# Message passing on a graph: a biased product kept in PSUM, and sorting slots in three regions with adjacent rows

### What does this kernel compute?

```python
C = 0.5 * (jnp.cos(edge_length * PI / CUTOFF) + 1.0)
C = C * (edge_length <= CUTOFF) * (edge_length >= 0.0)
h = z
for l in range(L):
    W = ssp(edge_attr @ mlp_w1[l] + mlp_b1[l]) @ mlp_w2[l] + mlp_b2[l]   # ssp(x) = softplus(x) - log 2
    W = W * C[:, None]
    xf = h @ conv_w1[l]
    msg = xf[src] * W
    agg = jax.ops.segment_sum(msg, dst, num_segments=N)
    x2 = agg @ conv_w2[l] + conv_b2[l]
    h = h + (ssp(x2) @ lin_w[l] + lin_b[l])
# output: layernorm(x + h)
```

### What does the change do?

Four things are done. (1) For a gathered unit, VectorE writes the sum with b2 back into PSUM (`p_w`) instead of into SBUF (`w_edge`) and reads it there for the product; TensorE's next product into that bank waits for the message instead of the bias. (2) Slots live in three regions that the windows use in turn. Each region is zeroed once, not once per window; from the fourth window on, the scatter waits until the window that used the region three windows before has been read back. Stale rows are masked: a slot's cutoff is multiplied by `held`, which is 1 where a record was written in this window. (3) The rows of a unit are numbered so that the four (for spills three) rows of one partition are adjacent: `back` is loaded as 128 runs of 1664 bytes instead of 512 of 416. (4) Turning, copies, one-hots and stores of the spill unit act on three tiles instead of four.

```diff
-    slots = wins * slot_units * UNIT
-    slot_rows = nc.dram_tensor("slot_rows", [slots, REC], F32, kind="Internal").ap()
+    slot_rows = nc.dram_tensor("slot_rows", [REGIONS * slot_units * UNIT, REC], F32, kind="Internal").ap()
...
-                if i == 2 and w + 1 < wins:
-                    prep_order.append(("zero", w + 1))
+                if w == 0 and i % 3 == 1 and i // 3 + 1 < REGIONS:
+                    prep_order.append(("zero", i // 3 + 1))
...
             def zero_slots(w):
                 rows = slot_rows[w * slot_units * UNIT:(w + 1) * slot_units * UNIT, :]
-                if w >= 2:
-                    sp.wait_ge(slots_zeroed[w % 2], 16 * ZERO_PARTS * (w // 2))
...
-                    sp.dma_start(back[n % BACK_BUFS][:, :, :],
-                                 slot_rows[n * UNIT:(n + 1) * UNIT, :].rearrange("(t p) c -> p t c", p=P)
+                    first = (w % REGIONS * slot_units + i) * UNIT
+                    sp.dma_start(back[n % BACK_BUFS][:, 0:tiles_in(i), :].rearrange("p t c -> p (t c)"),
+                                 slot_rows[first:first + tiles_in(i) * TILE, :].rearrange("(p t) c -> p (t c)", t=tiles_in(i))
...
             for n, (w, i) in enumerate(sort_units):
                 if i == 0:
-                    wait_alone(pool, "pool", slots_zeroed[w % 2], 16 * ZERO_PARTS * (w // 2 + 1))
+                    if w < REGIONS:
+                        wait_alone(pool, "pool", slots_zeroed[w], 16 * ZERO_PARTS)
+                    else:
+                        wait_alone(pool, "pool", back_turned, (w - REGIONS + 1) * slot_units)
+                        wait_alone(pool, "pool", hots_made, (w - REGIONS + 1) * slot_units)
...
             def rank_pairs(w):
+                stepped(nc.vector.tensor_reduce(four_no[:, :], at_least[:, :, UNIT_TILES:src_blocks:UNIT_TILES], AX.X, ALU.add))
...
             def rank_spilled(w):
+                stepped(nc.vector.tensor_scalar(held[:, w, 0:src_blocks], p_near[:, held_at], row_no[:, :], None, ALU.is_gt))
...
             def rank_slots(w):
                 stepped(nc.vector.scalar_tensor_tensor(
-                    out=slot_f[:, :], in0=block_no[:, :], scalar=float(TILE), in1=rank_of[:, :], op0=ALU.mult, op1=ALU.add))
+                    out=slot_f[:, :], in0=rank_of[:, :], scalar=float(UNIT_TILES), in1=block_no[:, :], op0=ALU.mult, op1=ALU.add))
+                stepped(nc.vector.scalar_tensor_tensor(
+                    out=slot_f[:, :], in0=four_no[:, :], scalar=float(UNIT - UNIT_TILES), in1=slot_f[:, :],
+                    op0=ALU.mult, op1=ALU.add))
...
+                stepped(nc.vector.tensor_scalar(held[:, w, src_blocks:], slot_at[:, :], p_near[:, src_blocks + 1:src_blocks + 2],
+                                                None, ALU.is_lt))
...
                     dve.wait_ge(back_loaded[j], 16 * (n // BACK_BUFS + 1))
+                    c = cut_held[n % 2]
+                    some, at = tiles_in(i), i * UNIT_TILES
+                    nc.vector.tensor_tensor(c[:, 0:some], back[j][:, 0:some, CUT], held[:, w, at:at + some],
+                                            ALU.mult).then_inc(cut_masked, 1)
...
-                    for t in range(UNIT_TILES):
+                    dve.wait_ge(cut_masked, n + 1)
+                    for t in range(some):
                         last = nc.vector.tensor_scalar(hots_new[k][:, t, :], node_no[:, :], back[j][:, t, REL:REL + 1],
-                                                       back[j][:, t, CUT:CUT + 1], ALU.is_equal, ALU.mult)
+                                                       c[:, t:t + 1], ALU.is_equal, ALU.mult)
...
+            def weights_of(s, u):
+                return w_edge[s] if is_sorted(u) else p_w[s]
             def near():
                 def bias_w(m, p, u):
...
                     nc.vector.tensor_tensor(
-                        w_edge[turn(p, u)][:, 0:width(u)].rearrange("p (t f) -> p t f", f=P),
-                        p_w[turn(p, u)][:, 0:width(u)].rearrange("p (t f) -> p t f", f=P),
+                        weights_of(s, u)[:, 0:width(u)].rearrange("p (t f) -> p t f", f=P),
+                        p_w[s][:, 0:width(u)].rearrange("p (t f) -> p t f", f=P),
                         b2_all[:, bass.ds(2 * m + p, 1), :].to_broadcast([P, tiles_at(u), P]), ALU.add).then_inc(w_biased, 1)
...
-                    nc.vector.tensor_tensor(msg[turn(p, u)][:, cols], w_edge[turn(p, u)][:, cols], x[:, cols], ALU.mult
-                                            ).then_inc(msg_done, 1)
+                    nc.vector.tensor_tensor(msg[s][:, 0:width(u)], weights_of(s, u)[:, 0:width(u)], x[:, 0:width(u)],
+                                            ALU.mult).then_inc(msg_done, 1)
...
             def sums(n):
                 pe.wait_ge(sums_ready, n + 1)
-                nc.tensor.matmul(p_near[:, 0:src_blocks], below[:, :], block_sum_b[:, :], start=True, stop=True
+                nc.tensor.matmul(p_near[:, 0:src_blocks], below[:, :], block_sum_b[:, :], start=True, stop=True)
+                nc.tensor.matmul(p_near[:, held_at], ones_b[:, :], block_sum_b[:, :], start=True, stop=True
                                  ).then_inc(sums_spread, 1)
...
                 def edge_w(m, p, u):
-                    pe.wait_ge(w_biased, freed(m, p, u, 2))
+                    pe.wait_ge(msg_done, freed(m, p, u, 2))
```

More of the change, by code:

```diff
@@ L51 @@
 ZERO_PARTS = 4
+REGIONS = 3
 SLOT_BUFS = 4
@@ L82, in gnn_resnorm @@
     assert groups * GROUP == nodes and layers % 2 == 0 and 2 * wins * slot_units % SLOT_BUFS == 0 and groups % 2 == 0 and halves <= BANK
-    assert src_blocks * TILE == SORTED * UNIT and SPILL == 1 and wins % 2 == 0
+    assert src_blocks * TILE == SORTED * UNIT and SPILL == 1 and wins > REGIONS and wins % 2 == 0
     steps = []
@@ L239, in gnn_resnorm @@
             block_no = early("block_no", [P, wt])
+            four_no = early("four_no", [P, wt])
+            slot_at = early("slot_at", [P, SPILL_TILES])
+            held = early("held", [P, wins, src_blocks + SPILL_TILES])
+            cut_held = [early(f"cut_held{j}", [P, UNIT_TILES]) for j in range(2)]
             pairs = early("pairs", [P, wt, wt], BF16)
@@ L318, in gnn_resnorm @@
         rel_ready = sem("rel_ready")
-        slots_zeroed = [sem(f"slots_zeroed{i}") for i in range(2)]
+        slots_zeroed = [sem(f"slots_zeroed{i}") for i in range(REGIONS)]
+        cut_masked = sem("cut_masked")
         rec_loaded = [sem(f"rec_loaded{j}") for j in range(LOAD_BUFS)]
@@ L553, in gnn_resnorm @@
             assert [q for kind, q in prep_order if kind == what] == list(range(those)), what
+        held_at = slice(2 * src_blocks, 3 * src_blocks)
         def picks_before(q):
@@ L580, in zero_slots @@
                     sp.dma_start(rows[part * some:(part + 1) * some, :].rearrange("(p r) c -> p (r c)", p=P), zeros[:, :]
-                                 ).then_inc(slots_zeroed[w % 2], 16)
+                                 ).then_inc(slots_zeroed[w], 16)
             sp.wait_ge(zeros_ready, 1)
@@ L606, in _ @@
                     sp.wait_ge(hots_made, n + 1)
-                    sp.dma_start(slot_hots[n], hots_new[n % HOTS_BUFS][:, :, :].rearrange("p t c -> p (t c)")
+                    some = tiles_in(slot_list[n][1])
+                    sp.dma_start(slot_hots[n, :, 0:some * SPAN], hots_new[n % HOTS_BUFS][:, 0:some, :].rearrange("p t c -> p (t c)")
                                  ).then_inc(hots_out[n % HOTS_BUFS], 16)
@@ L611, in _ @@
                     sp.wait_ge(turned_copied, n + 1)
-                    sp.dma_start(slot_attr[n], turned[n % TURNED_BUFS][META:REC, :]).then_inc(attr_out[n % TURNED_BUFS], 16)
+                    sp.dma_start(slot_attr[n, :, 0:tiles_in(i) * TILE], turned[n % TURNED_BUFS][META:REC, 0:tiles_in(i) * TILE]).then_inc(attr_out[n % TURNED_BUFS], 16)
                     if i < SORTED:
@@ L849, in _ @@
                     act.wait_ge(back_turned, n + 1)
-                    nc.scalar.copy(lo_row[n % TURNED_BUFS][:, :], p_back[n % 2][LO:LO + 1, :])
-                    nc.scalar.copy(turned[n % TURNED_BUFS][0:REC, :], p_back[n % 2][0:REC, :]).then_inc(turned_copied, 1)
+                    cols = slice(0, tiles_in(slot_list[n][1]) * TILE)
+                    nc.scalar.copy(lo_row[n % TURNED_BUFS][:, cols], p_back[n % 2][LO:LO + 1, cols])
+                    nc.scalar.copy(turned[n % TURNED_BUFS][0:REC, cols], p_back[n % 2][0:REC, cols]).then_inc(turned_copied, 1)
                 if what == "load":
@@ L969, in _ @@
             real = halves * UNIT_TILES
+            for t in range(SPILL_TILES):
+                stepped(nc.vector.tensor_scalar(slot_at[:, t:t + 1], row_no[:, :], float(SPILL_TILES), float(t), ALU.mult, ALU.add))
             dve.wait_ge(dst_loaded, 16)
@@ L1064, in rank_slots @@
                 stepped(nc.vector.scalar_tensor_tensor(
-                    out=slot_no[:, w, :], in0=slot_f[:, :], scalar=float(w * slot_units * UNIT), in1=slot_d[:, :],
```

(31 more changed lines are left out.)

### What does the profiler show before the change?

How to read it: one execution, slowest core, us unless ns; L and a number is a source line. 1 busy time by engine, 2 the same in 40 slices (tenths; PEclk the granted TensorE clock), 3 DMA queues, 4 the chain that set the end, 5 groups by cost and what they waited for, 6 DMA issues and landing times. The chain is left out here.

```text
span 7269.4 us, 212313 instructions
## 1 busy us (share of the span) xinstructions
PE 6367.2 (88%) x74697; PEld 4966.3 (68%) x74697; DVE 5102.8 (70%) x9045; ACT 4347.5 (60%) x7015; POOL 5157.6 (71%) x5220
## 2 busy tenths in 40 slices
PE   2433349999999999989999899999899999899997
PEld 1222227777777777777777677777677777677775
DVE  7665646777767777767777677777677777677776
ACT  1222226666666666656666666666566666566665
POOL 5555637777767777767777677777677777677774
PEclk7555559999999999999999999999999999999998
DMA  6888877777767777767777676777677776677765
GB/s 187 244 241 248 251 218 213 212 210 213 213 187 208 211 210 212 213 181 210 213 212 213 184 208 204 213 213 211 179 213 210 211 212 206 188 213 211 213 211 183
DMA packets 1062383, 1526.85 MB, mean 210 GB/s; under 512 B 253657, under 2 KB 617629, under 8 KB 1061013
## 3 DMA queue, kind: packets, MB, share of 16 engines
q1 hardware_dynamic: 844054, 1131.96, 50.2%
q0 software_dynamic: 166528, 334.50, 17.8%
q10 hardware_dynamic: 50750, 46.60, 2.1%
HBM read 1299.55 MB, written 215.52 MB: 208 GB/s over the span
## 5 line engine op out<-in xcount | busy, mean ns | idle before, releaser
L795 POOL DMA_INDIRECT xg<-xf_rows,src_all x4392 | 4308.5, 981 | 1553.6 <-issue 1383.0
L1466 PEld LDWEIGHTS p_w<-w_sb,ssp 128*128 128x128 f32 x16008 | 2117.2, 192 | 960.6 <-issue 840.5
L1457 PE MATMUL p_lin<-attr_sb,w_sb 101*128 101x512 f32 (+1 forms) x4048 | 2152.9, 613 | 72.7 <-DVE ssp L1202 27.9
L873 ACT ACTIVATE x_act<-p_lin 128x512 f32<-128x512 f32 (+1 forms) x2024 | 1197.4, 592 | 1668.7 <-PE p_lin L1457 1649.0
L1466 PE MATMUL p_w<-w_sb,ssp 128*128 128x128 f32 x16008 | 2125.5, 275 | 0.0
L1193 DVE TENSOR_TENSOR w_edge<-p_w,b_all 128x512 f32<-128x512 f32 (+1 forms) x2022 | 1379.3, 682 | 590.8 <-PE p_w L1466 519.3
L877 ACT ACTIVATE x_act<-x_act,half_col 128x512 f32<-128x512 f32 (+1 forms) x2024 | 1452.3, 718 | 71.1 <-issue 5.4
L1202 DVE SCALAR_TENSOR_TENSOR ssp<-p_lin,x_act 128x512 f32<-128x512 f32 (+1 forms) x2023 | 1375.2, 680 | 24.4 <-ACT x_act L877 14.8
L875 ACT ACTIVATE x_act<-x_act 128x512 f32<-128x512 f32 (+1 forms) x2024 | 1267.6, 626 | 64.1
L1502 PE MATMUL p_win<-slot_hot,msg 128*128 128x168 f32 x7224 | 1186.5, 307 | 8.9 <-DMA slot_hot<-slot_hots 4.9
L1502 PEld LDWEIGHTS p_win<-slot_hot,msg 128*128 128x128 f32 x7224 | 1049.3, 191 | 10.1 <-DMA slot_hot<-slot_hots 5.1
(11 more groups left out here) (147 smaller groups left out, 2438.2 us busy)
## 6 DMA issues: line engine op xcount, KB each, us to landing
slot_hot<-slot_hots SPq DMA_DIRECT2D x844, 336.0 KB
attr_sb<-attr_t SPq DMA_DIRECT2D x1101, 200.0 KB
attr_sb<-slot_attr SPq DMA_DIRECT2D x843, 200.0 KB
pick<-slot_pick SPq DMA_DIRECT2D x844, 125.0 KB
onehot<-near_hot SPq DMA_DIRECT2D x1102, 64.0 KB
xg<-xf_rows,src_all POOLq DMA_INDIRECT x4392
slot_hots<-hots_new SPq DMA_DIRECT2D x154, 336.0 KB, 9.0
slot_rows<-zeros SPq DMA_DIRECT2D x56, 572.0 KB, 7.2
```

What stands on the lines that cost most here:

```text
L795: nc.gpsimd.indirect_dma_start(out=xg[g % XG_BUFS][:, t * P:(t + 1) * P], out_offset=None, in_=xf_rows[p], in_offset=bass.IndirectOffsetOn ...
L873: nc.scalar.activation(x, p_lin[s][:, 0:width(u)], ACT.Abs).then_inc(abs_done, 1)
L1457: nc.tensor.matmul(p_lin[s][:, 0:width(u)], w1[w], attr_sb[j][0:lin_rows, 0:width(u)], start=True, stop=True).then_inc(lin_done, 1)
L1466: mm = nc.tensor.matmul(p_w[s][:, cols], ssp[s][:, cols], w2[p], start=True, stop=True)
```

### How fast was the old version?

| | before |
|---|---|
| median of 3 runs | 7259.71 us (7258.52 to 7260.85) |
| profiled execution | 7271.28 us, its span 7269.4 us |
| TensorE busy | 6367.2 us (88%) |
| VectorE busy | 5102.8 us (70%) |
| ScalarE busy | 4347.5 us (60%) |
| GpSimd busy | 5157.6 us (71%) |
| HBM read, written | 1299.55 MB, 215.52 MB |
| granted TensorE clock, mean | 0.919 |

### Faster or slower?

Faster: a run takes 1.5% less time than it did.

The changed kernel takes 7149.42 us (median of 4 runs, 7142.73 to 7159.41) against 7260.28 us before (7258.52 to 7262.55): ratio 0.9848, 95% interval 0.9831 to 0.9865, that is 111 us less.

What follows compares the result with a forecast made beforehand. It took the layers as bound by TensorE and the sorting stage by transfers. About 165 us of scaled transfer savings, limited by GpSimd's scatter, became 140 us off the stage with layers unchanged: 7120 us, range 7060 to 7190.

Steps and rivals of the forecast that it cites:

- The sign: Whole kernel: faster, given a chance of 0.94; within 0.2% 0.03, slower 0.03.
- three terms: Sorting stage: zeroing about 65 us and loads of back 65 us saved; layers: within 15 us of no change.
- the zeroing that is gone: Sorting stage: 44 of 56 zeroing transfers, 25 MB, go; 84 us at q1's rate, put at about 65.
- The adjacent rows: Sorting stage: 154 loads of back in one run of 1664 bytes per partition instead of four of 416 save 65 us.
- the split of the queue's time: q1, sorting stage: zeroes and stores at 2.9 us per MB leave 140 us for 26 MB of back, instead of 75.
- the two terms: Sorting stage: savings on zeroes and on loads of back, scaled from 800 to the stage's length, about 165 us.
- The layers: Layers, bound by TensorE: keeping the biased product of gathered units in PSUM stays within 15 us of no change.
- nothing is removed: Layers, VectorE: bias takes 682 ns and both product forms 685 and 687 ns, so moving edge weights saves no work.
- The path to GpSimd's scatter: Sorting stage: scatter, 587 us busy and 409 idle, limits the gain; faster transfers can give back its 250 us waiting for records.
- VectorE's added steps: Sorting stage: some 200 added VectorE steps of about 0.2 us fit into its idle time.
- The way to the other side: Layers: VectorE's bias and product take some 120 ns longer on 1182 units, TensorE waits, end at 7320 us; slower 0.03.

### Why was the prediction right, and where its steps were wrong?

**The time.** 7120 us was predicted, with a range of 7060 to 7190; 7149 was measured, 111 us less than before. The sign and the range held, but two of the three terms were wrong, in opposite directions, and that the total lies in the range is luck. The prediction took 140 us off the sorting stage and nothing off the layers. The stage gave 64 us by medians (the full change against the kernel with the PSUM edit alone); with unchanged layers, as predicted, that would have been about 7196 us, outside the range.

**The main cause: the zeroing that is gone.** The prediction gave the 44 zeroing transfers of 572 KB that fall away 65 us of transfer time. With those transfers put back into the changed kernel, aimed at a scratch tensor, it took 7217.97 us instead of 7149.42: 68.5 us. That is the larger part of the 111 us, and the size of this term was right. The signs of it were in the profile: in each 200 us from 200 to 1000 us the DMA engines were busy 79 to 84% of the time, TensorE and ScalarE under half of it, and one queue took 61.4% of the engines' time.

What the zeroes occupied is less clear. Every transfer on that queue is issued by SyncE, in order, and SyncE had little time left. Its rows in the timeline from 200 to 1000 us add up to 761 of 800 us before the change, 60 of them for 40 zeroing transfers, and to 668 us after it. An issue of zeroes took 0.42 us at the least and 1.2 us at the median (shortest, median and longest in ns):

```profile
L580 SPq DMA_DIRECT2D slot_rows<-zeros x56: 421/1205/3660, 18.9 to 889.5; - x56
```

Putting the zeroes back returns their bytes and their issues at once, so whether the engines' time or SyncE's is what came back stays open. With them back SyncE's rows add up to 721 us only, in a stage as long as the old one, which speaks against SyncE alone as the limit.

**The adjacent rows: the term that was mis-sized.** The prediction gave 65 us to loading a unit in 128 runs of 1664 bytes instead of 512 of 416. With the old row order put back in the changed kernel it took 7156.73 us, 7 us more, which the spreads cover. The step that failed is the split of the queue's time: the prediction assumed 2.9 us per MB for zeroes and stores and put all that was left, 140 us, on the loads. No row measured that. The loads' time to landing did not fall with the change: 9.6 us before, 9.8 after, 9.2 with the rows apart again. With the rows apart the queue carried 50,540 packets more from 200 to 1000 us, for 17 us more of its time. The prediction then scaled the two terms from 800 us to the length of the stage, to 165 us. The zeroes' term was already that of all 44 transfers; with the loads alone scaled, from 125 to 154, the sum is 145 us.

**The layers: the step that failed.** The prediction said that keeping the biased product of gathered units in PSUM removes nothing and moves the layers by less than 15 us, since VectorE's operations are as long from PSUM as from SBUF (682 to 689 ns, which held). With that edit alone the kernel before took 7213.7 us, 49 less. The step that failed is "nothing is removed": the prediction looked only at the length of VectorE's own instruction and not at what its operands do to GpSimd. With the product read from SBUF both of its inputs, `w_edge` and `xg`, lie in SBUF, and the 4392 gathers take 4308.5 us of GpSimd; with one input in PSUM they take 4152.0 to 4156.4 us. With TensorE's wait moved and the product left in SBUF they take 4303.9 us and nothing is gained (7270.29 us, ratio 1.0008), so it is the place of the operand and not the order on TensorE.

The traces show it gather by gather. Here one begins 0.28 us into such a product, in the kernel before and then in the changed one (start and length in us):

```profile
3009.08 0.69 DVE L1217 TENSOR_TENSOR msg<-w_edge,xg 128x512 f32<-128x512 f32 x1 [0.19 <-DVE w_edge L1193]
...
3009.36 1.23 POOL L795 DMA_INDIRECT xg<-xf_rows,src_all  x1 [0.30 <-issue]
```

```profile
3190.51 0.69 DVE L1249 TENSOR_TENSOR msg<-p_w,xg 128x512 f32<-128x512 f32 x1 [0.19 <-DVE p_w L1225]
...
3190.78 0.94 POOL L806 DMA_INDIRECT xg<-xf_rows,src_all  x1 [0.30 <-issue]
```

Counted over the whole timeline of the kernel before, 664 of its 4644 gathers began while a product of 128x512 with two SBUF inputs ran. 539 of these took over 0.97 us, and the 664 averaged 1.20 us. Of all other gathers 66 took that long, 60 of them begun during two instructions at the turns of the layers that also have both inputs in SBUF. In the changed kernel 567 gathers began during the product, and none took that long. The 539 all ended 0.81 to 0.83 us after the product, however early in it they had begun. So in these traces such a gather is held until the instruction with two SBUF inputs is over.

By the Trainium skill, SBUF - State Buffer, section Who interferes with whom, a VectorE instruction with two SBUF inputs contends with a GpSimd instruction that reads SBUF; the gather's indices lie in SBUF, and the traces agree. They do so too in the kernel with 1098 additional small additions, whose gathers took 4179.3 us with two SBUF inputs and 4152.9 us with one.

**How a shorter gather reaches the end.** The chain is read from the waits of the whole traces; no run changes one link of it alone. First the kernel before:

```profile
POOL xg L795 <- DMA xf_rows<-xf_now: 141.6, 5, 31.0
DVE msg L1217 <- DMA xg<-xf_rows,src_all: 75.2, 60, 6.2
PE p_near L1491 <- DVE agg_t L1229: 52.0, 43, 4.0
...
DVE msg L1217 <- DMA xg<-xf_rows,spill_src: 13.7, 14, 2.5
```

and the changed one:

```profile
POOL xg L806 <- DMA xf_rows<-xf_now: 231.4, 5, 47.2
...
DVE msg L1249 <- DMA xg<-xf_rows,src_all: 33.1, 21, 5.6
...
PE p_near L1524 <- DVE agg_t L1261: 23.1, 26, 3.1
...
DVE msg L1249 <- DMA xg<-xf_rows,spill_src: 2.8, 4, 1.1
```

(us in total, times, longest us.) VectorE waits for late gathers 36 us instead of 89. TensorE then waits 23 instead of 52 us for the sum of the near unit before. GpSimd is so far ahead that it waits 231 us at the turns of the layers for the new features, where it waited 142. TensorE's busy time from 2300 to 3300 us went from 971 to 979 us; 7.4 us per 1000 over 6192 us are 46 us, an estimate that comes near the 49.

**The path to GpSimd's scatter, and VectorE's added steps.** The prediction named the scatter's waiting for records, 250 us, as what faster transfers can give back. It fell to 171, and with the zeroes back it was 236, so that step was right. It held the added steps of VectorE, which mask the stale rows, harmless. They do add work: with the zeroes back, where the stage is as long as the old one, VectorE is busy 533 us from 200 to 1000 us instead of 498. Whether that costs time is not shown. The stage gained 7213.7 - 7149.4 = 64 us by medians, while zeroes and rows alone come to 68.5 + 7 = 76 us. The difference of 12 us would be the price of the mask, but it is as large as the spread, and no run took the mask away: this stays open.

**The way to the other side** was VectorE's operations getting 120 ns longer in PSUM. They measured 689 and 682 ns, so it did not come.

### What carries over to other kernels?

When a stage's DMA engines are busy around 80% and its compute engines are not, look first for transfers that need not be sent at all: here they gave 68.5 us, and runs made four times as long gave about 7. Before giving a term to longer runs, look at whether the small ones land later; here they did not. Look also at how much time the engine that issues the transfers has left. When GpSimd issues gathers beside VectorE, count how many of VectorE's inputs lie in SBUF: moving one operand to PSUM left VectorE's time alone and, as the only edit, took 156 us off GpSimd's gathers and 49 us off the end. A change that leaves an instruction's own duration alone can still move another engine's row; compare all engines' rows for unedited instructions.

### What did the runs show of the hardware that was not expected?

- A gather of GpSimd has the same median, 944 ns, in both kernels; only the mean falls, from 981 to 946 ns for the 4392 near ones. So the contention is in a minority of them, those that begin while VectorE works on two SBUF inputs, and a median hides it.
- A gather held by such an instruction ended 0.80 to 0.84 us after it, whether the instruction was the product of 128x512, of 0.69 us, or an addition of 128x256, of 0.43 us. So the cost depends on when the gather begins: 1.41 us on average for those that begin 0.05 to 0.15 us into the product, 1.02 us for those 0.45 to 0.55 us into it, 1.14 us for those 0.05 to 0.15 us into the addition.
- VectorE hardly shows the contention on its own side: the product of gathered units averages 685 ns from SBUF and 682 ns from PSUM.
- Loads in runs of 416 bytes landed no later than loads in runs of 1664 bytes (9.2 against 9.8 us) while the DMA engines were busy near 80%.
